# Context projections of a two-layer cross-attention kernel: weights awaited one at a time, turned tiles made one chunk ahead

## What was changed

- The wait for all four weights becomes four waits on semaphores of their own. The first weight is split first; the others are split ahead of the first chunk's key groups 0, 2 and 4. TensorE waits for a weight's low half at the first group that uses it.
- Key biases are loaded right behind the first weight, value biases last, on separate semaphores.
- `xh` and `xl` get a second buffer. The next chunk's two turned groups are made ahead of the last two value groups of the chunk in hand, and so take ring places 14 and 15 of 18 in place of 0 and 1.

```diff
-        xh = s.sb("xh", [P, CCT, CH], F16)
-        xl = s.sb("xl", [P, CCT, CH], F16)
+        xh = s.sb("xh", [P, 2, CCT, CH], F16)
+        xl = s.sb("xl", [P, 2, CCT, CH], F16)
...
-        r = Ring([("t", 0, j) for j in range(CCT)] + [("k", z, j) for z in range(2) for j in range(CT)]
-                 + [("v", z, j) for z in range(2) for j in range(TT)], {"t": "dve", "k": "dve", "v": "dve"})
+        KEYS, VALUES = [("k", z, j) for z in range(2) for j in range(CT)], [("v", z, j) for z in range(2) for j in range(TT)]
+        TURNED = [("t", 0, j) for j in range(CCT)]
+        r = Ring(KEYS + VALUES[:-2] + TURNED + VALUES[-2:], {"t": "dve", "k": "dve", "v": "dve"})
...
+        turned_by = lambda i: i * NF + (r.index(*TURNED[-1]) + 1 if i else NF)
+        split_at = {("k", 0, 0): 1, ("k", 0, 2): 2, ("k", 1, 0): 3}
...
                 for z in range(4):
-                    sp.dma_start(w32[:, z], rearranged_weight(io[names[z]])).then_inc(w_loaded, 16)
-                for z in range(2):
-                    sp.dma_start(bcol[:, z, :], io[biases[z]].rearrange("(k p) -> p k", p=P), allow_slow_non_contiguous=True).then_inc(b_loaded, 16)
-                    sp.dma_start(brow[:, z, :], row_of(io[biases[2 + z]])).then_inc(b_loaded, 16)
+                    sp.dma_start(w32[:, z], rearranged_weight(io[names[z]])).then_inc(w_loaded[z], 16)
+                    if z == 0:
+                        for y in range(2):
+                            sp.dma_start(bcol[:, y, :], io[biases[y]].rearrange("(k p) -> p k", p=P), allow_slow_non_contiguous=True).then_inc(bc_loaded, 16)
+                for y in range(2):
+                    sp.dma_start(brow[:, y, :], row_of(io[biases[2 + y]])).then_inc(br_loaded, 16)
...
             @block.tensor
+                def turned(i):
+                    pe.wait_ge(in_loaded, 16 * i + 16)
+                    for j in range(CCT):
+                        g = r.index(*TURNED[j])
+                        if i:
+                            pe.wait_ge(dve_free, (i - 1) * NF + r.last_user(g)[1])
+                        for t in range(TT):
+                            mm = pe.transpose(ring[:, g % RING, t * P:(t + 1) * P], cin[:, t, j * P:(j + 1) * P], const["ident"][:])
+                        mm.then_inc(tr_done, 1)
+
+                turned(0)
                 for i in range(0, NCTX):
-                    pe.wait_ge(in_loaded, 16 * i + 16)
+                    pe.wait_ge(dve_free, turned_by(i))
                     for g, (kind, z, j) in enumerate(r.groups):
+                        if kind == "t":
+                            if j == 0 and i < last:
+                                turned(i + 1)
+                            continue
                         _, need = r.last_user(g)
                         pe.wait_ge(dve_free, i * NF + need)
+                        if j == 0:
+                            pe.wait_ge(wl_done, z + 1 + 2 * (kind == "v"))
...
-                        if g == CCT:
-                            pe.wait_ge(dve_free, i * NF + CCT + NF)
-                            pe.wait_ge(wl_done, 4)
...
             @block.scalar
-                act.wait_ge(w_loaded, 64)
-                for z in range(4):
+                def split(z):
+                    act.wait_ge(w_loaded[z], 16)
                     act.activation(wh[:, z], w32[:, z], ACT.Copy, scale=WS).then_inc(wh_done, 1)
-                act.wait_ge(bs_done, 1)
+
+                def turned(i):
+                    for j in range(CCT):
+                        act.wait_ge(tr_done, START + i * CCT + j + 1)
+                        if j == 0 and i >= 2:
+                            act.wait_ge(grp_done, START + (i - 1) * NP)
+                        act.activation(xh[:, i % 2, j, :], ring[:, r.index(*TURNED[j]) % RING, :], ACT.Copy).then_inc(hi_done, 1)
+
+                split(0)
+                turned(0)
                 for i in range(0, NCTX):
...
+                    for g, (kind, z, j) in enumerate(KEYS):
+                        if i == 0 and (kind, z, j) in split_at:
+                            split(split_at[kind, z, j])
+                        if g == 0:
+                            if i == 0:
+                                act.wait_ge(bs_done, 1)
                             act.wait_ge(stored, START + NST * i)
                             act.wait_ge(sq_done, START + i * 2 * CT)
...
+                    if i < last:
+                        turned(i + 1)
...
             @block.vector
-                for z in range(4):
+
+                def split(z):
                     dve.wait_ge(wh_done, z + 1)
                     dve.scalar_tensor_tensor(out=wl[:, z], in0=w32[:, z], scalar=WS, in1=wh[:, z], op0=ALU.mult, op1=ALU.subtract).then_inc(wl_done, 1)
-                dve.wait_ge(b_loaded, 64)
+
+                def turned(i):
+                    for j in range(CCT):
+                        dve.wait_ge(hi_done, i * NHI + j + 1)
+                        dve.tensor_tensor(xl[:, i % 2, j, :], ring[:, r.index(*TURNED[j]) % RING, :], xh[:, i % 2, j, :], ALU.subtract).then_inc(dve_free, 1)
+
+                split(0)
+                turned(0)
+                dve.wait_ge(bc_loaded, 32)
```

More of the change, by code:

```diff
@@ L230, in project_context @@
         norm = s.pb("norm", [P, 2, CH])
-        w_loaded, b_loaded, wh_done, wl_done, bs_done = s.sems("w_loaded b_loaded wh_done wl_done bs_done")
+        w_loaded = s.sems("w_loaded0 w_loaded1 w_loaded2 w_loaded3")
+        bc_loaded, br_loaded, wh_done, wl_done, bs_done = s.sems("bc_loaded br_loaded wh_done wl_done bs_done")
         in_loaded, tr_done, grp_done, hi_done, dve_free = s.sems("in_loaded tr_done grp_done hi_done dve_free")
         sq_done, norm_done, norm_read, stored = s.sems("sq_done norm_done norm_read stored")
-        r = Ring([("t", 0, j) for j in range(CCT)] + [("k", z, j) for z in range(2) for j in range(CT)]
-                 + [("v", z, j) for z in range(2) for j in range(TT)], {"t": "dve", "k": "dve", "v": "dve"})
+        KEYS, VALUES = [("k", z, j) for z in range(2) for j in range(CT)], [("v", z, j) for z in range(2) for j in range(TT)]
+        TURNED = [("t", 0, j) for j in range(CCT)]
+        r = Ring(KEYS + VALUES[:-2] + TURNED + VALUES[-2:], {"t": "dve", "k": "dve", "v": "dve"})
         NF = r.n
-        NHI = CCT + 2 * CT
+        NK = len(KEYS)
+        NP = NK + len(VALUES)
+        NHI = CCT + NK
+        last = NCTX - 1
+        turned_by = lambda i: i * NF + (r.index(*TURNED[-1]) + 1 if i else NF)
+        split_at = {("k", 0, 0): 1, ("k", 0, 2): 2, ("k", 1, 0): 3}
         NST = 16 * (2 * 2 + 2)
@@ L252, in _ @@
                 for z in range(4):
-                    sp.dma_start(w32[:, z], rearranged_weight(io[names[z]])).then_inc(w_loaded, 16)
-                for z in range(2):
-                    sp.dma_start(bcol[:, z, :], io[biases[z]].rearrange("(k p) -> p k", p=P), allow_slow_non_contiguous=True).then_inc(b_loaded, 16)
-                    sp.dma_start(brow[:, z, :], row_of(io[biases[2 + z]])).then_inc(b_loaded, 16)
+                    sp.dma_start(w32[:, z], rearranged_weight(io[names[z]])).then_inc(w_loaded[z], 16)
[4 more added lines that the diff above has]
+                    sp.dma_start(brow[:, y, :], row_of(io[biases[2 + y]])).then_inc(br_loaded, 16)
                 def stores(i):
                     for z in range(2):
-                        wait_alone(sp, s.sp_passed, dve_free, i * NF + CCT + CT * (z + 1) + NF)
+                        wait_alone(sp, s.sp_passed, dve_free, i * NF + CT * (z + 1) + NF)
                         for part, dst in ((kh, scr["KH"]), (kl, scr["KL"])):
@@ L262, in stores @@
                     for z in range(2):
-                        wait_alone(sp, s.sp_passed, dve_free, i * NF + CCT + 2 * CT + TT * (z + 1) + NF)
+                        wait_alone(sp, s.sp_passed, dve_free, i * NF + (NK + TT if z == 0 else NF - CCT * (i == last)) + NF)
                         sp.dma_start(values_of(scr["VC"][z], i), v[:, z]).then_inc(stored, 16)
-                for i in range(0, NCTX - 1):
+                for i in range(0, last):
                     wait_alone(sp, s.sp_passed, tr_done, START + (i + 1) * CCT)
@@ L269, in _ @@
                     stores(i)
-                stores(NCTX - 1)
+                stores(last)
                 sp.wait_ge(stored, START + NST * NCTX)
@@ L282, in _ @@
                         out = ring[:, g % RING, :]
                         c = slice(j * P, (j + 1) * P)
[L284 to L288, removed]
-                        if g == CCT:
-                            pe.wait_ge(dve_free, i * NF + CCT + NF)
-                            pe.wait_ge(wl_done, 4)
+                        xs = [tiles(x[:, i % 2], c if kind == "v" else slice(None)) for x in (xh, xl)]
@@ L292, in _ @@
                         if kind == "k":
-                            mm = split_product(pe, out, tiles(wh[:, z], c), tiles(wl[:, z], c), tiles(xh), tiles(xl), CCT)
```

(40 more changed lines are left out.)

## What the kernel has to compute

```python
# layer 0 (kc, vc) and layer 1 (kh, vh): the context rows are 4096 in all, 256 wide
kc = _heads(cross_input @ Wck + bck)      # Wck, Wcv: 256 x 512
vc = _heads(cross_input @ Wcv + bcv)
kh = (k @ Wk + bk).reshape(B, LKV, HEADS, D_K).transpose(0, 2, 1, 3)   # k = v = ctx_512
vh = (v @ Wv + bv).reshape(B, LKV, HEADS, D_K).transpose(0, 2, 1, 3)   # Wk, Wv: 256 x 512
```

## Baseline

| what | value |
|---|---|
| median of 3 runs | 2210.05 us (2208.82 to 2220.13) |
| the profiled execution's own time | 2208.39 us |
| its span in the trace | 2206.7 us |
| TensorE busy | 2042.9 us, 93% of the span |
| VectorE busy | 1561.4 us, 71% |
| ScalarE busy | 1395.4 us, 63% |
| mean granted TensorE clock | 0.974 |
| VectorE `wl` splits (L339), x4 | 4.6 us |
| ScalarE `wh` splits (L307), x4 | 3.9 us |

### One profiled run, no edit

The page is one execution under the profiler, slowest core; times in us unless marked ns, Lnnn a source line. Parts: engine busy times, 40 slices in busy tenths (PEclk is TensorE's granted clock), DMA queues, the critical chain, the costliest instruction groups (busy, mean ns, idle before and its releaser), DMA issues. The chain is left out here.

```text
span 2206.7 us, 49715 instructions
## 1 busy us (share of the span) xinstructions
PE 2042.9 (93%) x21372; PEld 858.4 (39%) x21372; DVE 1561.4 (71%) x1901; ACT 1395.4 (63%) x1660; POOL 359.7 (16%) x354
## 2 busy tenths in 40 slices
PE   6997899799999999999969999999799999999986
PEld 2443344334434434434334444444333333333332
DVE  4555654288988988989966343432369999999967
ACT  3222322299999898998834222222199999999925
POOL 2323222100000000000303020201012330000004
PEclk9999899899999999999979999999899999999988
DMA  4655536463575666657434101030177777778631
GB/s 158 202 194 191 168 116 174 131 130 86 123 159 126 131 145 133 138 128 186 97 92 139 56 21 58 20 82 20 39 160 176 170 169 167 162 163 175 147 124 76
DMA packets 170841, 283.02 MB, mean 128 GB/s; under 512 B 19113, under 2 KB 121969, under 8 KB 158450
## 3 DMA queue, kind: packets, MB, share of 16 engines
q1 hardware_dynamic: 158082, 188.50, 30.1%
q0 software_dynamic: 12528, 91.23, 20.6%
HBM read 116.89 MB, written 71.50 MB: 85 GB/s over the span
## 5 line engine op out<-in xcount | busy, mean ns | idle before, releaser
L1081 ACT ACTIVATE att_pt<-att_sc 128x1024 f32<-128x1024 f32 (+1 forms) x1216 | 1093.7, 1061 | 39.3 <-PE att_sc L999 14.8
L1124 DVE TENSOR_TENSOR att_acc<-att_acc,att_pt 128x1024 f32<-128x1024 f32 (+2 forms) x752 | 840.3, 1176 | 91.5 <-ACT att_pt L1081 81.5
L995 PE MATMUL att_sc<-const_shared_q,const_shared_k 97*32 97x512 f16 x4096 | 284.2, 385 | 23.6 <-PEq L388 17.4
L995 PE MATMUL att_sc<-keys_ctx_q,keys_ctx_k 97*32 97x512 f16 x4096 | 281.2, 380 | 7.3 <-ACT att_pt L1081 7.0
L1013 PE MATMUL att_po<-att_pt,keys_ctx_v 128*32 128x512 f32 x2048 | 265.5, 595 | 0.0
L1013 PE MATMUL att_po<-att_pt,const_shared_v 128*32 128x512 f32 x2048 | 264.8, 593 | 0.0
L1093 POOL DMA_DIRECT2D att_pt<-att_pt x87 | 76.2, 876 | 1024.8 <-PE att_po L1013 1024.8
L995 PEld LDWEIGHTS att_sc<-const_shared_q,const_shared_k 97*32 97x32 f16 x4096 | 97.9, 96 | 263.8 <-issue 134.0
L995 PEld LDWEIGHTS att_sc<-keys_ctx_q,keys_ctx_k 97*32 97x32 f16 x4096 | 98.5, 96 | 244.6 <-issue 120.4
L1124 DVE TENSOR_TENSOR att_acc<-att_pt 128x1024 f32<-128x1024 f32 (+1 forms) x96 | 108.7, 1174 | 27.5 <-ACT att_pt L1081 24.8
L1665 DVE TENSOR_TENSOR ffn_htl<-ffn_h,ffn_hth 128x512 f16<-128x512 f32 x64 | 47.6, 748 | 97.2 <-POOL ffn_hth L1594 97.2
(11 more groups left out here) (260 smaller groups left out, 2901.5 us busy)
## 6 DMA issues: line engine op xcount, KB each, us to landing
att_pt<-att_pt POOLq DMA_DIRECT2D x87, 1024.0 KB, 8.4
VC<-ctx_v SPq DMA_DIRECT2D x16, 1024.0 KB, 4.2
KH<-ctx_kh SPq DMA_DIRECT2D x16, 512.0 KB, 3.0
KL<-ctx_kl SPq DMA_DIRECT2D x16, 512.0 KB, 4.0
const_shared_v<-VC SPq DMA_DIRECT2D x8, 1024.0 KB, 8.0
keys_ctx_v<-VC SPq DMA_DIRECT2D x8, 1024.0 KB, 8.6
const_shared_k<-KH SPq DMA_DIRECT2D x16, 384.0 KB, 10.5
keys_ctx_k<-KH SPq DMA_DIRECT2D x16, 384.0 KB, 9.2
```

Of the source, the lines that this page charges most:

```text
L995: mm = pe.matmul(sc[keys, 2 * (u % SLOTS) + h, cut:CH], seg.k[0:SK, kt // TT, head, kt % TT * P + band * D:kt % TT * P + (band + 1) * D], ...
L1081: act.activation(exps(i)[:, 2 * pair:2 * pair + 2, cut:CH], sc[:, 2 * (u % SLOTS):2 * (u % SLOTS) + 2, cut:CH], ACT.Exp, scale=EXP_SCALE). ...
L1124: dve.tensor_tensor(a[:, heads, cut:CH], other[:, heads, cut:CH], p[:, heads, cut:CH], ALU.add).then_inc(add_done, 1)
```

## Forecast, written ahead of the run

TensorE was taken to set the first stage's pace, idle in the waits only for turned halves. Savings of 8 us at the start and 11.6 us at seven boundaries, 19.6 us off 2210.05, gave 2190.5 us, range 2185 to 2199.

## On the chip

Change in run time: -0.89%.

The changed kernel takes 2192.59 us (median of 5 runs, 2190.16 to 2195.29) against 2210.05 us before: the ratio over all runs is 0.9911 with a 95% interval of 0.9887 to 0.9935, so it is faster by 0.9% (the two medians alone give 0.9921). Its profiled execution took 2190.16 us, with a span of 2188.4 us (2206.7 us before).

The account below looks back on a forecast made before the run.

Parts of the forecast that it names:

- The start: First stage's start: key products begin by 12.6 us instead of 20.41, saving about 8 us.
- The bound: Latest start of key products: 8.3 + 0.98 + 1.16 + 2.2 = 12.6 us, for landing, two split halves, turned halves.
- The three later splits: First stage: the other three weight splits fall into gaps of engines faster than TensorE's groups; charged nothing.
- The reading of the waits: First stage: TensorE stands idle in the waits only for turned halves, 23.0 us in 8 waits.
- the sum: Whole kernel: 8 + 11.6 = 19.6 us off 2210.05, giving 2190.5 us; TensorE's first-stage gain should pass to the end.
- The boundaries: Seven chunk boundaries: the halves' split runs under two value groups, so the 1.66 us wait vanishes seven times, 11.6 us.
- The store's wait: Chunk boundaries: first key eviction waits for the value store; six banks' 7.8 us against about 5 us keep it off-path.
- The danger that the prediction named: Boundaries: context load closer behind the value store delays it until the ring fills; TensorE gives all 11.6 us back.
- A slightly lower clock in the attention: Long attention stages: a slightly lower granted clock takes the other 8 us; with the context-load delay, 2210 us, no change.

## Afterwards

### Why the prediction was right

The prediction said 2190.5 us, and the kernel took 2192.59 us (0.9911 of before). The main cause is the one it named: TensorE paces the context projections, and its waits there were taken away. The stage now ends 21.5 us earlier (195.9 us and not 217.4), 8.9 us of it from the start and 12.6 us from the seven chunk boundaries. About 3 us are lost again in the first attention stage.

- The start. The step said that one weight's landing and split, then the turned halves, let the key products begin at 12.6 us at the latest, 8 us earlier than before. They began at 11.5 us, 8.9 us earlier. The bound added 2.2 us for the turned halves behind the weight's split; in fact ScalarE split the turned tiles while VectorE was still at the weight's low half, and products began 1.25 us after that one ended. With only the weights awaited one by one, and the turning left as before, they began at 12.4 us, and the first weight had landed 0.9 us later there. So 8 to 9 us is the term, and how the first loads share the DMA engines decides within it.
- The three later splits. Charging nothing for them was right: with that same change of the weights alone the stage ended 7.6 us earlier after a start 8.0 us earlier.
- The reading of the waits. The prediction took it that TensorE stands idle in this stage only for turned halves. It also waits 7.0 us for the first chunk's load (6.6 us after the change); that lies ahead of the first weight's landing and changed nothing in the sum.
- The boundaries. The step was seven waits of 1.66 us, covered by two value groups, 11.6 us. It measured 12.6 us. The wait went entirely, and the turning itself costs less between value groups: from the product three places ahead of the turning to the first one behind it 1.52 us pass, and 0.65 us where no turning stands between, so it costs 0.87 us. Before the change it held TensorE for 1.09 us:

```profile
188.33 1.09 PE L286 MATMUL ctx_ring<-const_ident,ctx_cin 128*128 128x128 f32 x8
```

With the second buffer kept and the turning moved behind the last value group, 1.03 us of wait came back at each boundary and the stage ended 6.7 us later: what pays is the work that covers the split, not the buffer.

- The store's wait. The step said that the key groups start about 2.7 us earlier against the value store, and that six banks keep the wait for it off the path, 7.8 us of products against about 5 us until the store lands. It held. The first key eviction now starts 4.5 us after the first key product at the last boundary and 5.5 us at the six others, against 1.8 and 2.6 us before. The danger that the prediction named, a context load closer behind the store, came to 0.1 to 0.2 us: from the store's issue to that eviction 5.0 us passed before and 5.2 us after where a load follows, and 4.2 us in both where none does. The margin was less than thought all the same. With a ring of four banks TensorE stalled 1.5 us a boundary and the stage ended 11.3 us later; six have about 0.9 us to spare.
- What it left out. The sum took it that what TensorE gains in this stage passes to the end. The first attention stage took 713.0 and 713.3 us in two profiles before and 716.1 and 716.9 us in two after. The cause is shown to be the number of instructions: the change repeats the wait for each weight's low half in every chunk, which adds 23 semaphore instructions to TensorE's stream. Taking 21 of them away brought the stage to 713.2 us and the whole to 2189.16 us (0.9905 of before, interval 0.9889 to 0.9920, which overlaps that of the change itself). Adding 24 to the kernel before brought it to 716.9 us and the whole to 2213.56 us against 2211.25. How they cost 3 us is read from the traces: 2.0 us are longer stalls at places where TensorE runs out of instructions, and 0.9 us is eight products at the attention's end that ran at a granted clock of 0.50 and not 1.00. A slightly lower clock in the attention was named in the prediction as a way to miss, at 8 us.

The sum was right within 2.1 us partly by luck, since two terms too small, by 0.9 and 1.0 us, met a loss of 3 us that was not in it.

### What to carry to other kernels

Where the pacing engine waits for a small chain of other engines at each turn of a loop, a second buffer pays only as far as enough of its own work stands between making and use; add up that cover (here two groups of 1.3 us against a wait of 1.66 us; with only 0.62 us of short products as cover, 1.03 us of it came back). Taking one wait away uses up slack elsewhere: check how long the ring lasts against the next wait, and at every boundary; the last one, with no load left, was the mildest here. Leave out waits that are already fulfilled, or put them in the first turn only: in a long unrolled stream their number moves stalls in stages far behind.

### What the runs showed of the hardware

TensorE ran dry of instructions at fixed places of its stream, for 0.3 to 1.9 us each, and a second profile of the same kernel has the longer ones at the same matmuls. Each of those over 0.85 us ended, with the next matmul's start, 2.6 to 3.2 us after a packet of the instruction queue had started; this was so in the kernel before, in the changed one, in the changed one without 21 of its waits and in the one before with 24 more. Counted in instructions of the whole stream, the long stalls stand in all four at 10,917, 13,477, 16,037, 18,597 and 21,157, to within one, 2560 apart, and every stall of 0.5 us or more stands a multiple of 256 from these. 23 more instructions ahead of the attention thus move the places 12 matmuls ahead, as each matmul has its weight load. That the missing instructions are the cause is read from these two patterns. The page of the changed kernel counts the packets:

```profile
q8 instruction: 172, 2.82, 0.5%
```

2.82 MB in 172 packets are 16.4 KB each. The Trainium skill, page "Runtime: NRT & Kernel Launch", section "Instruction fetch mechanics", says that an engine's instruction memory is refilled in 16 KiB blocks of 256 instructions by the sequencer's own DMA queue, and that the cost of crossing a block is mostly hidden. The packet size agrees, and 2560 instructions are ten such blocks. Mostly hidden holds for the first stage, where no such stall of TensorE appears; in the attention stage up to 1.9 us at a place was not hidden. Why only some blocks come late was not tried.

The granted clock fell to 0.50 behind some waits of TensorE and not behind others of the same length. Behind a wait of 2.8 us for VectorE it was 0.61 over the next 4 us in the kernel before, and 1.00 in the kernel that kept the second buffer but turned the tiles last; this was worth 1.5 us.

Between kernels, the stretch from the next stage's first load to the first value product of the attention also varied, from 220.6 to 225.1 us, in no order that goes with the change. It goes with the granted clock: 220.6 to 221.2 us where that was 0.93 to 0.94, 222.1 to 225.1 us where it was 0.91 to 0.92. Differences of single medians below 3 us were therefore judged by the stretches in the traces.
